# Two of the polynomial's sums made by accumulating transfers, and the order of a row's operations changed

### What does this kernel compute?

```python
x_ri = _ln_c(x)
forget_gate = sigmoid(x_ri @ Wf + bf + 2.0)
input_gate = sigmoid(x_ri @ Wi + bi)
delta = softplus(x_ri @ Wd + bd) * 0.1
Bx_r, Bx_i = Br * x_r - Bi_ * x_i, Br * x_i + Bi_ * x_r
inp_r, inp_i = delta_r * gate_r * Bx_r, delta_i * gate_i * Bx_i
def step(h_r, h_i):
    Ah_r, Ah_i = Ar * h_r - Ai * h_i, Ar * h_i + Ai * h_r
    return fg_r * Ah_r + inp_r, fg_i * Ah_i + inp_i
x = x + h_after_16_steps
t = t + ffn(_ln_t(t))
```

### What was edited?

Two of the polynomial's sums leave VectorE. GpSimd issues, behind its last power of a row, a transfer that adds `det1` to `half1` (this was part of `e1`) and one that adds `n_coef` to `det4` (this was `n2`); the sign of the determinant's coefficient is turned for it. `b2e1` waits for the first, `b1` and the sum on TensorE (`n1`) for the second. The first norm's power goes from GpSimd to ScalarE (Ln, Exp, Square) with two small steps on VectorE. The squares of ScalarE and the polynomial's steps on VectorE take whole tiles instead of halves. On ScalarE the three squares behind `trace2` stand ahead of the first half of `ln_x1`, and all twelve gate units ahead of the copy of the scalar part. On VectorE `mag2` goes behind `b_straight`, `inv_mag` between the two halves of `gain`, and `fah` 2 and 3 ahead of `b4`. TensorE's order is unchanged but for `n1`.

```diff
-KK, AC = DT4, TR4
+KK, K1, AC = DT4, FSUM, TR4
...
+            pe.wait_ge(chain, chain_at(r, "dk1", ALL))
+            pe.wait_ge(n2_ready, 16 * (r + 1))
             for h in range(2):
-                pe.wait_ge(chain, chain_at(r, "dk1", h))
-                for t in (KK, NN):
+                for t in (KK, K1):
                     last = nc.tensor.matmul(psA[h][:, :, :].rearrange("p a b -> p (a b)"), ident[:, :],
-                                            t[:, h * HB:(h + 1) * HB, :].rearrange("p b c -> p (b c)"), start=t is KK, stop=t is NN)
+                                            t[:, h * HB:(h + 1) * HB, :].rearrange("p b c -> p (b c)"), start=t is KK, stop=t is not KK)
                 last.then_inc(n_sums, 1)
...
-            pool.wait_ge(var1_ready, r + 2)
-            TT(rstd1[:, :], moment[0][5][:, :], minus_half[:, :], ALU.pow).then_inc(root1_ready, 1)
...
+        if has_chain(r):
+            pool.wait_ge(squares, square_at(r, "trace1_half_sq"))
+            pool.wait_ge(traces, 2 * (r + 1))
+            pool.sem_inc(pool_step, 1)
+            nc.gpsimd.dma_start(HS1[:, :, :], DT1[:, :, :], accum_op=ALU.add).then_inc(e1_ready, 16)
+            pool.wait_ge(chain, chain_at(r, "dk2", ALL))
+            pool.sem_inc(pool_step, 1)
+            nc.gpsimd.dma_start(KK[:, :, :], NN[:, :, :], accum_op=ALU.add).then_inc(n2_ready, 16)
...
-            for h in range(2):
-                if after in ("trace1", "det1"):
-                    act.wait_ge(traces, 2 * r + (1 if after == "trace1" else 2))
-                else:
-                    act.wait_ge(chain, chain_at(r, after, h))
-                nc.scalar.activation(halves(dst, h), halves(src, h), ACT.Square, bias=bias).then_inc(squares, 1)
+            if after in ("trace1", "det1"):
+                act.wait_ge(traces, 2 * r + (1 if after == "trace1" else 2))
+            else:
+                act.wait_ge(chain, chain_at(r, after, ALL))
+            nc.scalar.activation(dst[:, :, :], src[:, :, :], ACT.Square, bias=bias).then_inc(squares, 1)
...
+            nc.scalar.activation(log_var[:, :], moment[0][5][:, :], ACT.Ln).then_inc(log_done, 1)
+            act.wait_ge(log_done, r + 2)
+            nc.scalar.activation(guess[:, :], log_var[:, :], ACT.Exp, scale=-0.5).then_inc(guess_done, 1)
+            act.wait_ge(guess_done, r + 2)
+            nc.scalar.activation(guess_var_sq[:, :], guess[:, :], ACT.Square).then_inc(guess_ready, 1)
...
+        if has_chain(r):
+            square("trace2_sq", TR4, TR2, "trace2")
+            square("trace2_half_sq", HS2, TR2, "trace2", 0.5)
+            square("det4", DT4, DT2, "trace2")
         if has_last(r):
             act.wait_ge(norm2_ready, r)
             if from_row(r, 2):
                 act.wait_ge(gram_added, 2 * (r - 1))
             lnx(0)
         if has_chain(r):
-            square("trace2_sq", TR4, TR2, "trace2")
-            square("det4", DT4, DT2, "trace2")
-            square("trace2_half_sq", HS2, TR2, "trace2", 0.5)
+            square("trace4_half_sq", HS4, TR4, "trace4", 0.5)
         if has_last(r):
             lnx(HB)
-        if has_chain(r):
-            square("trace4_half_sq", HS4, TR4, "trace4", 0.5)
-        gates(0, 9)
+        gates(0, UNITS)
...
-        gates(9, UNITS)
...
-            v.wait_ge(coef_raw, r + 2)
-            STT(mag2[:, :], msq[:, 0:H], SPECTRAL_EPS, msq[:, H:2 * H], A, A).then_inc(mag2_ready, 1)
...
+        if has_next(r):
+            v.wait_ge(guess_ready, r + 2)
+            v.wait_ge(var1_ready, r + 2)
+            STT(newton[:, :], moment[0][5][:, :], -0.5, guess_var_sq[:, :], M, M).then_inc(norm1_step, 1)
+            v.wait_ge(coef_raw, r + 2)
+            STT(mag2[:, :], msq[:, 0:H], SPECTRAL_EPS, msq[:, H:2 * H], A, A).then_inc(mag2_ready, 1)
+            v.wait_ge(norm1_step, base1 + 6)
+            STT(rstd1[:, :], newton[:, :], 1.5, guess[:, :], A, M).then_inc(norm1_step, 1)
+            v.wait_ge(norm1_step, base1 + NORM1_STEPS)
+            norm_shift(0, rstd1, nmr1, norm1_ready)
+        if has_chain(r):
             at("b_cross", lambda h: TT(full(PBuf, h), crossed(XN, h), cf2(5, False, NB), M))
...
         if has_next(r):
             v.wait_ge(mag_guess_ready, r + 2)
             STT(mag_newton[:, :], mag2[:, :], -0.5, guess_sq[:, :], M, M).then_inc(coef_step, 1)
+        if has_chain(r):
+            at("gain", lambda h: STT(full(IG, h), full(SP, h), 0.1, full(IG, h), M, M), [0], needs="softplus")
+        if has_next(r):
+            v.wait_ge(coef_step, base_c + 1)
+            STT(inv_mag[:, :], mag_newton[:, :], 1.5, mag_guess[:, :], A, M).then_inc(coef_step, 1)
+        if has_chain(r):
+            at("gain", lambda h: STT(full(IG, h), full(SP, h), 0.1, full(IG, h), M, M), [1], needs="softplus")
...
+            norm_parts(1, norm2_step, base2, LN2_EPS)
+            norm_var(1, norm2_step, base2, var2_ready)
...
-            at("trace2", lambda h: STT(pair(TR2, h), pair(DT1, h), -2.0, pair(TR2, h), M, A), square="det2")
+            at("trace2", lambda h: STT(TR2[:, :, :], DT1[:, :, :], 2.0, TR2[:, :, :], M, A), square="det2")
...
-            at("n4", lambda h: STT(pair(NN, h), pair(TR4, h), 1.0, pair(DT4, h), A, M), needs="trace4", square="det4")
+            v.wait_ge(root2_ready, r)
+            norm_shift(1, rstd2, nmr2, norm2_ready)
+        if has_chain(r):
+            at("trace4", lambda h: STT(TR4[:, :, :], DT2[:, :, :], -2.0, TR4[:, :, :], M, A), square="trace2_sq")
+            at("e2", lambda h: STT(HS2[:, :, :], HS2[:, :, :], -0.25, DT2[:, :, :], A, S), square="trace2_half_sq")
+            at("n4", lambda h: STT(NN[:, :, :], TR4[:, :, :], 1.0, DT4[:, :, :], A, M), needs="trace4", square="det4")
...
+            at("fah", fah, [2, 3], sums=ah_sums)
...
+            STT(q_next[:, 3, :], msq[:, 0:H], -1.0, msq[:, H:2 * H], M, S).then_inc(coef_ready, 1)
...
-        at("fah", fah, [2, 3], sums=ah_sums)
...
-        at("n2", lambda h: TT(pair(KK, h), pair(KK, h), pair(NN, h), A), needs="dk2")
...
+        at("b4e2", lambda h: TT(HS4[:, :, :], HS4[:, :, :], HS2[:, :, :], M))
+        at("dk2", lambda h: TT(KK[:, :, :], KK[:, :, :], DT2[:, :, :], M), needs="k2")
+        at("b2", lambda h: STT(HS2[:, :, :], HS4[:, :, :], 1.0, NN[:, :, :], A, S), needs="b4e2")
+        at("k1", lambda h: STT(K1[:, :, :], TR1[:, :, :], 1.0, HS2[:, :, :], A, M), needs="b2")
+        v.wait_ge(e1_ready, 16 * (r + 1))
+        at("b2e1", lambda h: STT(HS2[:, :, :], HS1[:, :, :], -0.25, HS2[:, :, :], A, M))
+        at("dk1", lambda h: STT(K1[:, :, :], K1[:, :, :], -1.0, DT1[:, :, :], M, M), needs="k1")
+        v.wait_ge(n2_ready, 16 * (r + 1))
+        at("b1", lambda h: STT(HS2[:, :, :], HS2[:, :, :], 1.0, KK[:, :, :], A, S), needs="b2e1")
...
```

More of the change, by code:

```diff
@@ L29 @@
     (["inp"], [0, 1]), (["inp"], [2, 3]), (["a_straight", "a_cross"], [0]), (["a_straight", "a_cross"], [1]),
-    (["trace2"], [0, 1]), (["fah"], [0, 1]), (["trace4"], [0, 1]), (["n4"], [0, 1]), (["e1"], [ALL]), (["e2"], [0, 1]),
-    (["b4"], [0, 1]), (["k2"], [0, 1]), (["dk2"], [0, 1]), (["fah"], [2, 3]), (["b4e2"], [ALL]), (["n2"], [ALL]),
-    (["b2"], [0, 1]), (["k1"], [0, 1]), (["dk1"], [0, 1]), (["b2e1"], [0, 1]), (["b1"], [0, 1]),
+    (["trace2"], [ALL]), (["fah"], [0, 1]), (["trace4"], [ALL]), (["e2"], [ALL]), (["n4"], [ALL]), (["fah"], [2, 3]),
+    (["b4"], [ALL]), (["k2", "b4e2", "dk2", "b2"], [ALL]), (["k1", "b2e1", "dk1", "b1"], [ALL]),
     (["matrix_part"], [0, 1]), (["scalar_part"], [0, 1]),
 ) for name, part in ((n, p) for p in parts for n in names)]
-SQUARES = ["trace1_sq", "det2", "trace1_half_sq", "trace2_sq", "det4", "trace2_half_sq", "trace4_half_sq", "scalar_coef"]
+SQUARES = ["trace1_sq", "det2", "trace1_half_sq", "trace2_sq", "trace2_half_sq", "det4", "trace4_half_sq", "scalar_coef"]
 def metaformer(nc, x, gate_w, gate_b, taps, dft, ident_in, ffn_w, ffn_v, gamma, beta, out):
@@ L57, in chain_at, with square_at @@
         return r * len(CHAIN) + (CHAIN.index(step) + 1)
-    def square_at(r, name, half):
-        return r * (2 * len(SQUARES)) + (2 * SQUARES.index(name) + half + 1)
+    def square_at(r, name, half=0):
+        return r * (len(SQUARES) + 1) + (SQUARES.index(name) + half + 1)
     x1_dram = nc.dram_tensor("x1_dram", [T, NB, C], F32, kind="Internal").ap()
@@ L103, in metaformer @@
             moment = [[sb(f"{n}{i}", [P, NB]) for n in ("mean_dif", "square_sum", "mean_sum", "dif_sq", "var_half", "var")] for i in (1, 2)]
+            log_var, guess, guess_var_sq, newton = [sb(n, [P, NB]) for n in ("log_var", "guess", "guess_var_sq", "newton")]
             rstd1, nmr1, rstd2, nmr2 = [sb(n, [P, NB]) for n in ("rstd_x", "nmr_x", "rstd_x1", "nmr_x1")]
@@ L133, in metaformer @@
             var2_ready = sem("var2_ready")
-            root1_ready = sem("root1_ready")
+            log_done = sem("log_done")
+            guess_done = sem("guess_done")
+            guess_ready = sem("guess_ready")
             root2_ready = sem("root2_ready")
@@ L142, in metaformer @@
```

(86 more changed lines are left out.)

### Where does the old version spend its time?

One profiled execution on the slowest core, in us unless ns is written; L12 is line 12 of the kernel. 1 busy time (PEld: TensorE's weight loads), 2 busy tenths in 40 slices (PEclk: granted clock), 3 DMA queues, 4 the chain that ended last, 5 costly groups with the idle time before them and its releaser, 6 DMA issues. The chain is left out here.

```text
span 8915.2 us, 123291 instructions
## 1 busy us (share of the span) xinstructions
PE 6369.7 (71%) x32270; PEld 4512.0 (51%) x32270; DVE 7570.3 (85%) x16231; ACT 5824.3 (65%) x12020; POOL 2768.6 (31%) x1285
## 2 busy tenths in 40 slices
PE   6676666667666666666666666666666666999998
PEld 4444444444444444444444444444444445888887
DVE  7999999999899999899899899999999995666665
ACT  6666666666666666666666667666666663555554
POOL 3333333333333333333333333333333331000000
PEclk8888888888888888888888888888888887999999
DMA  2333333333333333333333332333333324888887
GB/s 66 74 74 78 73 78 78 77 71 74 74 76 74 78 78 78 70 73 76 76 75 77 78 77 70 73 77 75 76 77 78 75 65 106 202 196 199 203 196 160
DMA packets 975107, 831.00 MB, mean 93 GB/s; under 512 B 76368, under 2 KB 892496, under 8 KB 958032
## 3 DMA queue, kind: packets, MB, share of 16 engines
q1 hardware_dynamic: 900688, 554.81, 23.1%
q0 software_dynamic: 73728, 268.47, 16.0%
HBM read 284.13 MB, written 270.53 MB: 62 GB/s over the span
## 5 line engine op out<-in xcount | busy, mean ns | idle before, releaser
L267 PE MATMUL ps_add<-prod_a,ident 128*128 128x512 f32 x2048 | 1268.9, 705 | 1804.0 <-DVE prod_b L671 1699.2
L318 PEld LDWEIGHTS ps_gate<-gate_w,xn_t 128*128 128x128 f32 x12288 | 1455.5, 197 | 61.2 <-issue 61.2
L474 ACT ACTIVATE xn<-x_row,nmr_x,rstd_x 128x128 f32<-128x128 f32 x2048 | 826.8, 482 | 1004.4 <-DVE nmr_x L636 1004.4
L318 PE MATMUL ps_gate<-gate_w,xn_t 128*128 128x128 f32 x12288 | 1471.3, 279 | 0.0
L267 PEld LDWEIGHTS ps_add<-prod_a,ident 128*128 128x128 f32 x2048 | 386.5, 221 | 2111.6 <-DVE prod_b L671 1672.2
L375 POOL DMA_DIRECT2D x_row<-prod_a x256 | 227.6, 892 | 3282.1 <-DVE prod_a L759 3250.9
L267 PE MATMUL ps_add<-prod_b,ident 128*128 128x512 f32 x2048 | 1163.9, 653 | 0.0
L482 ACT ACTIVATE ln_x<-x_row,nmr_x,rstd_x 128x128 f32<-128x128 f32 x2048 | 814.0, 480 | 308.3 <-DVE nmr_x L636 308.3
L304 PE MATMUL ps_gram<-ln_x 128*128 128x129 f32 x4096 | 614.5, 311 | 412.6 <-ACT ln_x L482 412.6
L304 PEld LDWEIGHTS ps_gram<-ln_x 128*128 128x128 f32 x4096 | 559.6, 219 | 623.7 <-ACT ln_x L482 623.7
L1101 ACT ACTIVATE y_t<-ps_z,vec 128x256 f32<-128x256 f32 x1056 | 500.4, 474 | 458.5 <-PE ps_z L1035 458.4
(11 more groups left out here) (146 smaller groups left out, 15124.4 us busy)
## 6 DMA issues: line engine op xcount, KB each, us to landing
x_block<-x_dram SPq DMA_DIRECT2D x264, 512.0 KB, 5.8
x_row<-in_x_dram SPq DMA_DIRECT2D x256, 512.0 KB, 5.3
x_row<-prod_a POOLq DMA_DIRECT2D x256, 512.0 KB, 5.4
x_row<-inp_vec POOLq DMA_DIRECT2D x256, 512.0 KB, 4.9
x_dram<-x_row SPq DMA_DIRECT2D x128, 1024.0 KB, 3.9
out_dram<-out_half SPq DMA_DIRECT2D x1024, 128.0 KB, 3.1
dft_row<-in_dft_dram SPq DMA_DIRECT2D x128, 64.0 KB, 5.1
norm_block<-norm_dram SPq DMA_DIRECT2D x132, 16.0 KB, 3.9
```

The costliest lines, as they stand in the source:

```text
L267: last = nc.tensor.matmul(psA[bank][:, :, :], ident[:, :], four(t, g), start=t is terms[0], stop=t is terms[-1])
L318: last = nc.tensor.matmul(psG[:, u % 4, b * C:(b + 1) * C], XNT[:, 4 * g + b, :], wg[:, k * C:(k + 1) * C], start=True, stop=True)
L474: last = nc.scalar.activation(XN[:, b, :], x_of(m, 1)[:, b, :], ACT.Identity, bias=nmr1[:, b:b + 1], scale=rstd1[:, b:b + 1])
```

### How fast was the old version?

| what | value |
|---|---|
| time, median of 3 runs | 8915.09 us (8912.98 to 8916.06) |
| the profiled execution's own time, its span | 8917.02 us, 8915.2 us |
| VectorE busy, of 1000 us in the first stage | 903 to 907 us |
| ScalarE, TensorE, GpSimd busy, same stretches | 684 to 687, 668 to 674, 367 to 371 us |
| one row of the first stage (start of L759 to the next start of L759: 4007.21 and 4064.55 us) | 57.34 us |
| VectorE, an operation on 128x1024 values from SBUF (L731, `e1`; L753, `n2`) | 1.22 us |
| VectorE, the same as two halves of 128x512 (L754) | 1.29 us |
| GpSimd, `forget_sum` (L382) | 2.35 us |

### Faster or slower?

Change in run time: +4.1%.

The changed kernel takes 9279.47 us (9270.68 to 9284.97, three runs) against 8915.09: ratio 1.0408, 95% interval [1.0384, 1.0432], slower where 8695 was forecast. Spread over the 127 passes that have a row before them, the 364 us are 2.9 us a row. The profiled execution's span is 9277.6 us; the second stage did not change (TensorE is 99% busy in 1100 us of it in both).

What follows compares the result with a forecast made beforehand. VectorE was taken to bound the first stage (90% busy, 57.34 us a row): about 8.5 us gone and 6.5 us come leave 1.7 to 1.9 us a row, some 220 us over 128 rows, so 8695 us, range 8540 to 8820.

Steps and rivals of the forecast that it cites:

- work off VectorE: VectorE: `e1`, `n2` and halves made whole free 3.3 us a row, less 0.3 us for two new small steps.
- waits before `trace4`, `b4`, the second norm's shift: VectorE: the wait of `trace4` (2.7 us a row) and that of `b4` (0.7) end.
- `inv_mag` held by a GpSimd product: VectorE: ahead of `gain`'s second half `inv_mag` (2.04 us) meets no GpSimd product, which saves 1.8 us.
- wait before `mag2`: VectorE: the 1.7 us wait before `mag2` goes, about 1.5 us of it returning as a collision.
- collision with the forget products: Behind the statistics, VectorE's small norm steps meet GpSimd's two forget products (4.7 us): about 1.5 us comes back.
- wait before the last `fah`: VectorE before `fah` 3: squares, `ln_x1`, gram and sum take near 10.4 us against 5.9 of work; waits about 4.5.
- wait for the transfer before `b1`: VectorE before `b1`: the sum by transfer needs about 6.5 us, 4.7 covered, so it waits about 2 us.
- What goes: VectorE's row: work and waits removed, less the returning 1.5 us collision, about 8.5 us in all.
- what comes: VectorE's row: new waits before `fah` 3 (4.5 us) and `b1` (2 us), together 6.5; the 1.5 us collision was netted separately.
- way to the other side: Second transfer lands 3 us late, a forget product splits `scalar_part` (1 us more): row about 2 us longer, near 8950 us.

Runs made afterwards that it cites:

- Both orders mended: Changed kernel with the fourth `fah` sum ahead of the first gram and the forget products held until `scalar_part` is done: 8568.05 us, ratio 0.9611.

### Why was the prediction wrong?

The main cause of the slower time is the order, not the transfers: with both sums back on VectorE and the new order kept, the changed kernel took 9292 us, with the transfers 9279. Two places in the order cost. First, VectorE waits 5.7 us a row before the last of the four `fah` products, because TensorE makes its sum only behind a gram that waits for `ln_x1`, which now follows three squares on ScalarE; putting that one sum ahead of the gram took 471 us off (8809 us). Second, GpSimd's two forget products run into the last half of `scalar_part` (VectorE's product with the copied scalar part, in two halves) and hold it 4.1 us a row; holding the products until that half was done took 299 us off (8980 us), and reading the last three gate units behind the scalar part's copy, as before, 255 us (9024 us). Both orders mended gave 8568 us.

The terms a row, forecast against measured in the changed kernel:

| term | forecast, us | measured, us |
|---|---|---|
| work off VectorE (two sums, whole tiles, less two small steps) | -3.0 | -2.5 (over some 100 whole rows 52.1 and 51.9 us busy a row, less collisions of 1.8 and 4.1) |
| waits before `trace4`, `b4`, the second norm's shift | -3.4 | -3.7, all gone |
| `inv_mag` held by a GpSimd product | -1.8 | -1.8 (2.04 to 0.22) |
| wait before `mag2` | -1.7 | -1.7 |
| collision with the forget products | +1.5 | +4.1 (6.53 for both halves of `scalar_part`, not 2.44) |
| wait of `scalar_part` for the copied scalar part | 0 | +0.6 |
| wait before the last `fah` | +4.5 | +5.7 |
| wait before the last `inp` | 0 | +1.5 |
| wait for the transfer before `b1` | +2.0 | +0.7 |
| sum | -1.9 | +2.9 |

What goes was forecast nearly rightly; what comes was 8.0 us a row in the forecast and 12.6 on the chip.

The step that failed most is that "the small norm steps now meet GpSimd's two forget products", of which "about 1.5 us" was to come back. The collision was foreseen in the wrong place. The forecast took the products to start behind `scalar_part`. But all gates are now read before the scalar part is copied, so GpSimd need not wait for them: the first product starts about when the first half ends, and the second follows without a gap. In 9 of 17 rows VectorE also pauses there, up to 1.3 us, for the late copy; in the other eight it doesn't, and the products get in all the same. One such row:

```profile
3001.03 7.29 DVE L787 TENSOR_TENSOR inp_vec<-inp_vec,trace 128x1024 f32<-128x1024 f32 x2
3002.26 2.67 POOL L384 TENSOR_TENSOR forget_prod<-forget 128x1024 f32<-128x1024 f32 x1
3004.56 2.66 POOL L384 TENSOR_TENSOR forget_sum<-forget 128x1024 f32<-128x1024 f32 x1
```

From the start of the first half to the end of the second it is 7.0 to 7.3 us in 16 of the 17 rows, with the pause or without. The forecast named this in its way to the other side (a product "slips between the two halves", "for 1 us more"), but priced it far too low: with the products held, 1.3 us came back at the norm steps, and with them let in, 4.1 stood in `scalar_part`.

The Trainium skill, "SBUF — State Buffer", section "SBUF: two separate sides", states that a VectorE instruction with two inputs in SBUF and a GpSimd one that reads SBUF lock each other out, and that whichever starts first holds for its whole instruction while the other blocks in full. The trace agrees that the half blocks in full; but where that sentence alone would have it wait for the first product only, the half that waited from 4033.52 us was passed by the second product, which started at 4034.52.

The second step that failed is the wait before the last `fah`, right in its mechanism and 1.2 us short. Gram and sum were costed by rows in which TensorE ran at its upper clock level. In 4 of the 16 rows between 3000 and 4000 us it did so again, and there the wait was the forecast 4.5 us (luck has a small part in it: the chain behind `trace2` took 10.0 us, not 10.4, and VectorE's work 5.4, not 5.9):

```profile
3955.33 0.69 DVE L670 TENSOR_TENSOR prod_a<-ps_add,forget 128x512 f32<-128x512 f32 x1 [4.50 <-PE ps_add L272]
```

In the other 12 rows the gram ran at a granted clock of 0.53 to 0.81 and the wait was 6.1 to 6.2 us; 1.7 us more in 12 rows of 16 is the whole 1.2. Windows of the kernel after over the gram of the row above, then over the gram, the sum, and the scalar part's sums of a slow row, then of the kernel before over the scalar part's sums and the first gram (stretch, us, busy time of TensorE's matmuls, its weight loads, VectorE, ScalarE, GpSimd, then the granted clock, DMA share and GB/s):

```profile
3951.52:3953.41 1.89, 1.89 (x16) 1.89 (x17) 0.00 (x0) 1.89 (x4) 0.00 (x0) 1.00 0.00 0
4010.90:4013.70 2.80, 2.80 (x16) 2.80 (x17) 0.00 (x0) 2.80 (x7) 0.00 (x0) 0.65 0.00 0
4013.70:4015.30 1.60, 1.60 (x5) 0.70 (x4) 0.00 (x0) 1.60 (x5) 0.00 (x0) 0.55 0.00 0
4027.50:4032.70 5.20, 5.20 (x9) 2.18 (x10) 4.68 (x4) 0.60 (x1) 1.91 (x3) 0.67 0.18 35
```

```profile
4004.34:4008.00 3.66, 3.66 (x9) 1.75 (x10) 3.66 (x6) 0.60 (x1) 0.00 (x0) 1.00 0.00 0
4044.60:4046.50 1.90, 1.89 (x17) 1.90 (x18) 1.39 (x3) 1.90 (x4) 0.00 (x0) 1.00 0.00 0
```

In the slow row the gram takes 2.8 us instead of 1.9, and the scalar part's sums, up to the next instruction, 5.2 instead of 3.5: TensorE ran partly at the lower of its two levels (0.5, 1.2 GHz), where in the two stretches of the kernel before it ran at the upper (1.00, 2.4 GHz). It had stood 3.06 us for `ln_x1`, but so it had in the four fast rows; what decides between them stays open. The slow sums, in 9 of 16 rows, are also what makes the scalar part's copy late: the pauses between the halves fall in the same nine rows.

Not foreseen at all was the 1.5 us before the last `inp`. With `inv_mag` out of the way VectorE comes to it sooner, and TensorE, at granted 0.50 behind 13.8 us of standing (0.50 behind 13.2 in the kernel before), isn't done with the four sums and the transposes between them: most of the 1.8 us that `inv_mag` gave back were lost again here. This is read from the timelines and was not tried alone. The wait was in every kernel with the new order (24.9 to 26.4 us per 1000); with the last two sums closed up, among other changes, 18.4 were left.

The wait for the transfer was put at 2 us and was 0.7 here; with the wait before `fah` ended it was 2.4. With both orders mended the transfer is issued 1.2 us behind the row's last load instead of 6.5, and its landing goes from 4.5 us to 6.2. That the loads slow it fits both numbers and was not tried by itself.

### What carries over to other kernels?

An operation moved ahead in one engine's list takes with it every wait of the engines that feed it: follow its operand's list back to the last wait before moving it, and move that list's entry too. Here two sums by transfer changed the time by 13 us together in the slower order, and in the mended one the first by 8, both within the runs' spread, while the second cost 92 us: what an operation leaves free on a busy engine can go into its next waits. One sum moved ahead on TensorE and one wait added on GpSimd were worth 711 us. The fastest kernel run (8458.75 us, 5.1% under the kernel before) keeps the `e1` transfer, has `n2` on VectorE, the fourth sum ahead of the gram, the second gram last, and the forget products behind `scalar_part`.

### What did the runs show of the hardware?

- A VectorE product from SBUF that waits for a GpSimd product can be passed by the next GpSimd product: 4.8 us for 1.2 us of work in the row shown. In the other order GpSimd waits: the first forget product of the kernel before took 3.26 us beside `scalar_part`, 2.35 alone. Statistics with one input and products with an input in PSUM ran beside GpSimd at their usual time (1.63 us for eight, 1.27 for two).
- A short wait can cost twice on TensorE, but need not: behind the same 3.06 us of standing the first gram of the changed kernel took 1.9 us at a granted clock of 1.00 in 4 of 16 rows, and 2.3 to 3.5 us at 0.53 to 0.81 in the other 12. In the kernel before, the second gram stood 2.4 us and was slow in 10 of 18 rows.
- An accumulating transfer of 512 KB inside SBUF landed in 4.5 us, and in 6.2 close behind two loads of 512 KB.
